# Gather sums of a graph network: the one-hot operand read several times over in each matmul

## The diff under test

Each matmul of the sums reads its moving operand `r` times over through an axis of step zero, with `r = max(1, 128 // n)` for `n` columns, and writes `r` copies side by side into its PSUM bank. VectorE reads one copy of each result. In the first stage a moving operand of 4 to 44 columns becomes one of 88 to 128; in the second the operands of 4w and 3w columns change where they have 64 columns or fewer, and stay as they are above that.

```diff
+        def copies(n):
+            return max(1, P // n)
...
-                        to = ring[:, :, ds(at, w)]
-                        added.done(e.tensor_tensor(to, to, ps[:, g % 2, 0:DC * w].rearrange("p (c n) -> p c n", c=DC),
+                        to, n = ring[:, :, ds(at, w)], copies(w) * w
+                        added.done(e.tensor_tensor(to, to, ps[:, g % 2, 0:DC * n].rearrange("p (c n) -> p c n", c=DC)[:, :, 0:w],
                                                    ALU.add), "add")
...
+                        r = copies(w)
                         for c in range(DC):
+                            to = ps[:, g % 2, c * r * w:(c + 1) * r * w].rearrange("p (r w) -> p r w", r=r)
                             for j in range(2):
-                                mm = e.matmul(ps[:, g % 2, c * w:(c + 1) * w], got[:, 2 * (g % GB) + j, c * P:(c + 1) * P],
-                                              hot[:, g % HR, j, 0:w], start=(j == 0), stop=(j == 1))
+                                mm = e.matmul(to, got[:, 2 * (g % GB) + j, c * P:(c + 1) * P],
+                                              hot[:, g % HR, j, 0:w].unsqueeze(1).broadcast_to([P, r, w]),
+                                              start=(j == 0), stop=(j == 1))
...
         def edge_sums(e, bank, rows, hotw, w=WIN):
+            at = 0
             for c in range(DC):
+                n = 4 * w if c == 0 else 3 * w
+                r = copies(n)
+                to = ps[:, bank, at:at + r * n].rearrange("p (r n) -> p r n", r=r)
+                at += r * n
                 for j in range(2):
-                    at, n = (0, 4 * w) if c == 0 else (4 * w, 3 * w)
-                    mm = e.matmul(ps[:, bank, at:at + n], rows[j][:, c * P:(c + 1) * P], hotw[:, j, c * w:4 * w],
+                    mm = e.matmul(to, rows[j][:, c * P:(c + 1) * P],
+                                  hotw[:, j, c * w:4 * w].unsqueeze(1).broadcast_to([P, r, n]),
                                   start=(j == 0), stop=(j == 1))
             return mm
+
+        def sums_of(bank, w=WIN):
+            at = (copies(4 * w) - 1) * 4 * w
+            return ps[:, bank, at:at + SL * w].rearrange("p (k n) -> p k n", k=SL)
...
-                        added.done(e.tensor_tensor(to, to, ps[:, BANKS[g % len(BANKS)], 0:SL * w].rearrange("p (k n) -> p k n", k=SL),
-                                                   ALU.add), "add")
+                        added.done(e.tensor_tensor(to, to, sums_of(BANKS[g % len(BANKS)], w), ALU.add), "add")
```

More of the change, by code:

```diff
@@ L1959, in _ @@
                                 to = msg[:, :, ds(w * WIN, WIN)]
-                                e.tensor_tensor(to, to, ps[:, 0, 0:SL * WIN].rearrange("p (k n) -> p k n", k=SL),
+                                e.tensor_tensor(to, to, sums_of(0),
                                                 ALU.add).then_inc(s_add, 1)
```

## What the kernel has to compute

```python
def _L0_gnn_ref(x, edge_index, W1, b1, gamma, beta, W2, b2):
    src, dst = (edge_index[0], edge_index[1])
    agg = jax.ops.segment_sum(x[src], dst, num_segments=x.shape[0])
    h = agg + x
    h1 = h @ W1 + b1
    ...
def _L1_gnn_ref(node_in, edge_attr, edge_len_emb, ...):
    src = node_in[edge_src]
    ...
    messages = msg_ang * msg_rad
    agg = jax.ops.segment_sum(messages, edge_dst, num_segments=node_in.shape[0])
    return agg / np.float32(np.sqrt(NUM_NEIGHBORS))
...
xn = _layernorm(x, axis=-1)
x = x + _L0_gnn_ref(xn, edge_index, ...) + _L0_mix_ref(xn[None], ...)[0]
x = x + _L0_ffn_ref(_layernorm(x, axis=-1)[None], ...)[0]
xn = _layernorm(x, axis=-1)
x = x + _L1_gnn_ref(xn, edge_attr_4, edge_attr_10, ..., src, dst) + _L1_mix_ref(xn[None], ...)[0]
x = x + _L1_ffn_ref(_layernorm(x, axis=-1)[None], ...)[0]
```

## The kernel as it stood

| what | value |
|---|---|
| measured time, median of 3 runs | 3469.62 us (3467.43 to 3480.87) |
| the profiled execution: its own time, and its span | 3476.81 us, 3475.0 us |
| PE matmul, PE weight load, share of the span | 84%, 70% |
| VectorE, ScalarE, GpSimd, share of the span | 49%, 37%, 54% |
| mean granted TensorE clock | 0.858 of full speed |
| sums of the first stage: first and last matmul | 90.4 and 1178.2 us |
| sums of the second stage: first and last matmul | 2016.4 and 3038.5 us |

### Its profile

The page is one execution under the profiler, slowest core; times in us unless marked ns, Lnnn a source line. Parts: engine busy times, 40 slices in busy tenths (PEclk is TensorE's granted clock), DMA queues, the critical chain, the costliest instruction groups (busy, mean ns, idle before and its releaser), DMA issues. The chain is left out here.

```text
span 3475.0 us, 53558 instructions
## 1 busy us (share of the span) xinstructions
PE 2919.2 (84%) x14857; PEld 2435.9 (70%) x14857; DVE 1688.9 (49%) x5231; ACT 1293.9 (37%) x3732; POOL 1865.4 (54%) x2020
## 2 busy tenths in 40 slices
PE   0899899899989699579982399999988989859998
PEld 0777688888878688568871156766777777748887
DVE  5222245555555356623337455556655666623333
ACT  3222221111211155223331367878744554412221
POOL 3777777766656216734331357777777777500000
PEclk9898896666767799789995578999999999979999
DMA  6644465555655346833338434444446555522221
GB/s 191 175 140 133 138 180 176 173 168 163 181 163 165 112 152 204 221 88 96 94 91 259 151 100 119 119 123 118 124 140 176 163 159 151 141 80 71 70 68 54
DMA packets 326607, 485.59 MB, mean 140 GB/s; under 512 B 102134, under 2 KB 260689, under 8 KB 326234
## 3 DMA queue, kind: packets, MB, share of 16 engines
q0 software_dynamic: 93056, 232.28, 23.4%
q1 hardware_dynamic: 222701, 237.31, 23.0%
q10 hardware_dynamic: 10575, 12.80, 1.1%
HBM read 361.69 MB, written 120.42 MB: 139 GB/s over the span
## 5 line engine op out<-in xcount | busy, mean ns | idle before, releaser
L764 POOL DMA_INDIRECT g_got<-xn_d,idx x782 | 757.7, 969 | 308.9 <-issue 208.1
L2147 POOL DMA_INDIRECT g_got<-xm_d,idx x782 | 756.1, 967 | 292.2 <-issue 206.5
L1024 PEld LDWEIGHTS ps<-g_hot,g_got 128*128 128x128 f32 x3128 | 509.9, 245 | 129.9 <-issue 78.4
L1024 PE MATMUL ps<-g_hot,g_got 128*128 128x16 f32 (+10 forms) x3128 | 494.5, 310 | 81.3 <-DVE g_ring L885 40.3
L1807 PEld LDWEIGHTS ps<-g_hotw,g_got 128*128 128x128 f32 x3128 | 406.4, 197 | 137.7 <-issue 134.8
L1807 PE MATMUL ps<-g_hotw,g_got 128*128 128x48 f32 (+18 forms) x3128 | 415.5, 282 | 65.6 <-DVE g_hot L550 44.9
L2200 ACT ACTIVATE g_hotw<-g_hot,g_wr 128x28 f32<-128x28 f32 (+10 forms) x1564 | 356.7, 306 | 136.0 <-DVE g_hot L550 135.3
L1189 POOL TENSOR_TENSOR p_ln_rs<-p_ln_pre,neg_half 125x2 f32<-125x2 f32 x75 | 52.3, 697 | 626.7 <-DVE p_ln_pre L1184 626.7
L2271 DVE TENSOR_TENSOR g_ring<-g_ring,ps 128x84 f32 (+10 forms) x391 | 133.4, 341 | 307.0 <-PE ps L1807 173.6
L885 DVE TENSOR_TENSOR g_ring<-g_ring,ps 128x24 f32 (+10 forms) x391 | 80.8, 207 | 377.5 <-PE ps L1024 319.4
L1731 POOL DMA_INDIRECT z_d<-p_yj,p_to x108 | 122.3, 1133 | 201.2 <-DVE p_to L1754 179.4
(11 more groups left out here) (327 smaller groups left out, 4944.1 us busy)
## 6 DMA issues: line engine op xcount, KB each, us to landing
h_d<-g_hid SPq DMA_DIRECT2D x25, 1000.0 KB, 4.4
p_hid<-h_d SPq DMA_DIRECT2D x25, 1000.0 KB
p_xr<-jobs_d SPq DMA_DIRECT2D x54, 258.0 KB
g_got<-xn_d,idx POOLq DMA_INDIRECT x782
g_got<-xm_d,idx POOLq DMA_INDIRECT x782
g_half<-xmT_d SPq DMA_DIRECT2D x100, 125.0 KB
p_wj<-z_d SPq DMA_DIRECT2D x50, 224.0 KB
q_d<-g_qo SPq DMA_DIRECT2D x25, 250.0 KB
```

Source lines behind the costliest of these rows:

```text
L764: landed.start(e.indirect_dma_start(got[:, k % (2 * GB), :], None, xn_d[0:N, :], bass.IndirectOffsetOnAxis(ap=idx[:, k:k + 1], axis=0)), k ...
L1024: mm = e.matmul(ps[:, g % 2, c * w:(c + 1) * w], got[:, 2 * (g % GB) + j, c * P:(c + 1) * P], hot[:, g % HR, j, 0:w], start=(j == 0), stop ...
L2147: landed.start(e.indirect_dma_start(got[:, 2 * (g % GB) + j, :], None, xm_d, bass.IndirectOffsetOnAxis(ap=idx[:, 2 * g + j:2 * g + j + 1], ...
```

## Expected

It took TensorE at a low clock to pace the first gather stage from 522 us, then GpSimd's gathers: 3469.6 - 91 - 5 - 5 = 3369, with a little less gain taken 3380 us, range 3350 to 3435.

## Timing with the edit

Change in run time: -2.8%.

The changed kernel takes 3378.92 us (median of 8 runs, 3373.08 to 3384.01) against 3474.69 us for the kernel before, run beside it (3467.43 to 3480.93): a ratio of 0.9721, 95% interval 0.9708 to 0.9735, or 95.8 us less. The profiled execution spans 3376.6 us, its mean granted clock 0.925 where it was 0.858.

The account below looks back on a forecast made before the run.

Parts of the forecast that it names:

- The clock rises to 0.9 or more: First gather stage, 522 to 1216 us: TensorE's granted clock goes from 0.64 to 0.71 up to 0.9 or more.
- About 100 columns hide behind the next load: First-stage sums: 100 moving columns per record hide behind the next weight load, judged from 276 ns for 250 columns.
- The gathers then set the pace, so only their waits come back: First stage: records need 569 us instead of 694; of these 125 us only 91 us of waits return, plus about 5.
- 91 us of waits: First stage from 522 us: GpSimd's gathers wait 91.3 us for the sums to free buffers; 91 us counted as gained.
- 5 us at the end of the stage: End of the first gather stage: about 5 us gained besides the waits.
- The second stage gives 5 us: Second gather stage: only narrow windows change, at a clock near 0.9 already; 5 of 40.7 us of waits counted.
- a discount of 11 us for waits that would turn into others: Whole kernel: a little less gain taken, as some waits turn into others; 3380 us instead of 3369.
- It ends slower if the clock does not rise and the columns are not hidden: First-stage sums: added columns, half of them shown, add 80 us, 3550 us; slower by over 0.5% had chance 0.07.
- Its second half: First-stage sums: the added columns are not hidden; 80 columns at 1.1 ns for 1808 records, half shown, 80 us.

## Review

### Why the prediction was right, and which terms were off

**The main cause.** The kernel became 95.8 us faster (3474.69 to 3378.92 us, ratio 0.9721) because the wider moving operands raised TensorE's granted clock in the second half of the first gather stage, from 0.64 to 0.93 in 522 to 869 us, while their columns stayed hidden behind the weight loads; TensorE then fell below the gathers' pace. The clock's two levels are 1.2 and 2.4 GHz, and 0.64 and 0.93 are means over a stretch. With the copies in the first stage alone the kernel took 3389.16 us, 84.4 us less than before; with them only in that stage's later groups, 3390.05 us; in the second stage alone, 3462.72 us, 10.8 us less.

The pace of the gathers and the work of TensorE can be set side by side. A group needs two gathers of 128 rows; GpSimd does 69 of them in 87 us where it does not wait, 1.26 us each, so 2.52 us a group. TensorE's side is its busy time divided by the groups whose sums ran in the stretch (each group's sums are 8 records in the trace), from 522 us to 1216 us for the kernel before and to 1130 us for the others. The four others differ from it in the first stage alone; one record of the sums is their busy time over their number:

| first stage | clock, 522 to 869 us | one record of the sums | TensorE per group | time of the kernel |
|---|---|---|---|---|
| read once (kernel before) | 0.64 | 177 ns | 610.6 / 226 = 2.70 us | 3474 us |
| half the copies (36 to 64 columns) | 0.74 | 169 ns | 546.1 / 215 = 2.54 us | 3454 us |
| all copies (88 to 128 columns) | 0.93 | 141 ns | 477.1 / 224 = 2.13 us | 3389 us |
| twice the copies (220 to 256) | 1.00 | 223 ns | 579.0 / 217 = 2.67 us | 3491 us |
| read once, one extra wide matmul | 0.89 | 134 ns, and 420 ns twice a group | 571.2 / 211 = 2.71 us | 3473 us |

Only the kernel whose TensorE needs clearly less than 2.52 us a group has the full gain; with half the copies it stands at the gathers' pace on average, and a fifth of the gain is there. Taken to 1130 us as for the others, the kernel before has 553.7 / 207 = 2.67 us, which changes nothing in this.

**"The clock rises to 0.9 or more."** Right: 0.93 and 0.91. It was read off the second stage, whose sums already moved about 100 columns next to similar other work at 0.98. That added columns raise it, and not the form of the sums, is shown by one extra matmul of up to 384 columns in each group: the sums were left as they were, the clock went to 0.89, and their records fell from 177 to 134 ns. That they do not raise it evenly was not foreseen: with half the copies, where the sums moved 48 and 56 columns, the clock stayed at 0.63 and 0.66. The Trainium skill, page "TensorE: Matmul & The Clock Gate", section "Why this matters for your kernels", advises to leave no long idle gaps between bursts of matmuls, so that the clock does not fall back. This case's trace does not agree that gaps decide it here: in 522 to 869 us TensorE's matmuls stood idle for 31 of 347 us at 0.64 before, the longest wait 4.6 us, and for 73 us at 0.93 after the change, the longest wait 4.0 us; of what the change touches, the columns that TensorE moved are what is left to make the difference.

**"About 100 columns hide behind the next load."** Right: a record of 88 to 128 columns cost 141 ns at a clock of 0.93, one of 24 to 44 columns 134 ns at 0.89. Beyond that they show: 223 ns with 220 to 256 columns, 420 ns for the extra matmul, most of whose operands had 288 to 384. The Trainium skill, page "TensorE: Matmul & The Clock Gate", section "Step-by-step: what each phase is for", says that the next weights load while the present matmul runs; the 7 ns for some 80 columns agree. The forecast drew this from a comparison that it misread, without harm: it called the 276 ns that a 250-column record cost in the kernel before about its weight load, but the 272 ns that it had for a load are the mean duration of the sums' loads. The loads of those 250-column matmuls cost 223 ns of busy time each (151.5 us for 678), so at the low clock their columns already showed by some 50 ns.

**"The gathers then set the pace, so only their waits come back."** Right as a mechanism, mis-sized as a term. The forecast took 91 us of waits as wholly lost time, and 5 us at the end of the stage, 96 us; the stage measured 84. In the whole stage the gathers waited 100.7 us for the sums in 107 waits before, and 18.9 us in 62 after, a fall of 81.8 us; but idle time put down to issue grew by 11.4 us and the gathers' own time by 2.0 (757.7 to 759.7), which leaves 68.4 us, and 1149.7 - 78.8 less 1081.9 - 79.3 is 68.3. The reason lies in what idle time contains: a gather that waits for nothing has an issue gap of 0.31 us ahead of it (208.1 us for 674), and the idle time put down to the sums contains that gap. Of the 100.7 us, 107 x 0.31 = 33 were never to be had, and 67.5 were; the 18.9 us left are 62 gaps of 0.305 us, no wait at all. The rest of the stage's gain is its end: from the last gather to the last up-projection took 38.8 us before and 22.7 after, 16 us instead of the 5 forecast.

**"The second stage gives 5 us."** Too low: 14 us by the trace of the full change, 10.8 us with the copies there alone. Of its 40.7 us of waits from 2085 us on the forecast counted 5 as won; in the same part they fell to 26.2, by 14.5. From 2085 to 2346 us, where its windows are narrow, the clock was 0.90; with the copies there alone it was 0.99 in the same stretch. So the terms, 91 + 5 + 5 = 101 us, were 5 us too many in all, since the errors had opposite signs; a discount of 11 us for waits that would turn into others made it 90 us, 6 too few. That the forecast of 3380 us stood only 1 us from the 3378.92 measured was luck on top of this: the kernel before ran at 3474.69 us beside it, 5 us above the 3469.62 from which the sum started.

**"It ends slower if the clock does not rise and the columns are not hidden."** It did not come about. Its second half alone is enough, though: with twice the copies the clock was 1.00, and the kernel took 3491.49 us, 0.45% over before.

### What to carry to other kernels

Where TensorE sets the pace with narrow moving operands and its granted clock is low in that stretch, reading the operand several times through an axis of step zero can buy the clock for nothing, as long as each matmul's columns stay hidden behind the next weight load. Look at the granted clock afterwards: here it rose with 88 to 128 columns, and with 48 and 56 it did not. Spread the columns over the matmuls that are there, since one wide matmul of the same columns gave the clock and no time. Do it where TensorE ends the wait: 0.95 for 0.89 was worth nothing where the gathers were the pace. When waits are to be priced, take off the issue gap that each instruction would have had anyway.

### What the runs showed of the hardware that was not expected

The clock did not follow the added columns evenly. With half the copies it was 0.63 and 0.66 where the sums moved 48 and 56 columns, about the 0.63 and 0.64 with 24 and 28 in the same stretches of the kernel before, and 0.86 where they moved mostly 64. Why it rises there was not separated from the other work of that stretch and stays open.

A high busy share hid a slow clock: TensorE's matmuls were busy for 91% of 522 to 869 us (316 of 347) at 0.64, and with the copies for 79% (274 of 347) at 0.93 while 232 records more went through.

Reading an operand over a step of zero had no cost of its own that these rows show (141 against 134 ns with some 80 columns more), nor had VectorE's reading of one copy out of several: its add to the ring took 207 ns on average before and after.
